# A top-2 expert layer behind gated cross-attention: the first 128 rows of each expert by one-hot products in place of a scatter and a fetch

### What does this kernel compute?

```python
x = x + tanh(g_xattn) * cross_attention(layernorm(x), ctx)      # 16 heads, x: (2, 512, 128), ctx: (2, 32, 128)
xt = layernorm(x).reshape(-1, 128)                              # 1024 tokens
logits = xt @ Wg.T                                              # 8 experts
topk_logits, topk_idx = top_k(logits, 2)
w = softmax(topk_logits)
h = gelu(einsum('th,ehi->tei', xt, W1) + b1)                    # inner size 512, exact gelu
o = einsum('tei,eih->teh', h, W2) + b2
x = x + tanh(g_ffn) * sum over the two chosen experts of w * o
```

### What was edited?

The static blocks no longer read `sent`. VectorE compares a row of lane numbers with each token's rank, for each expert, which makes one-hot matrices; TensorE multiplies the rows by them and sums over the eight token tiles, so that the static blocks' inputs arrive turned in two banks. A second set of small products tells which token each lane holds, for the scatter of the results. Scatters to `sent` remain, for the spare blocks alone. The gate weight is left out of the rows and of the copy of a block's result, and is applied per token at the end. GpSimd splits the weights of seven experts in place of four, all seven ring loads are issued ahead of the rows, and of the 71 filler products 60 are left out. The cast of the second bias and its low half move to an earlier place, among the attention of batch 0.

```diff
@@ -50,13 +50,13 @@
     NB = E + SPARE
     RING = 7
     SENT = (8, 6, 2)
-    EARLY = 4
     CAP = B * N
     CHUNKS = CAP // P
-    RW = D + 2
-    ID_AT, GATE_AT = D, D + 1
-    ON_DVE = (4, 5, 6, 7)
-    ON_POOL = (0, 1, 2, 3)
+    RW = D + 1
+    ID_AT = D
+    A = E // 2
+    ON_DVE = (7,)
+    ON_POOL = (0, 1, 2, 3, 4, 5, 6)
     W1_HI, W1_LO, W2_HI, W2_LO, B2_AT, B1_AT = 0, I, 2 * I, 3 * I, 4 * I, 4 * I + D
     WR = B1_AT + 2 * C
...
@@ -271,10 +290,13 @@
         zT_bank = [[bank[2], bank[3]], half_bank]
         route_bank = bank[6]
         up_bank = [bank[2], bank[3], bank[7]]
-        turn_bank = [bank[4], bank[0]]
-        down_bank = [bank[5], bank[1]]
-
-        TURNS = [tuple(range(j, min(j + 2, NB))) for j in range(0, NB, 2)]
+        spread_bank = [bank[4], bank[5]]
+        turn_bank = [bank[4], bank[5]]
+        down_bank = [bank[0], bank[1]]
+        told_bank = [bank[7], bank[6]]
+        TOLD_AT = 256
+
+        TURNS = [tuple(range(j, min(j + 2, SPARE))) for j in range(0, SPARE, 2)]
...
             first = []
             for j in range(RING):
                 first.append(spare(j))
-                if j < EARLY:
-                    load_spare(j, first[j])
+                load_spare(j, first[j])
             for part, stores in enumerate(SENT):
                 sp.wait_ge(scattered[part], 16 * stores)
             for j in range(RING):
                 spare_rows(j, first[j])
-            for j in range(EARLY, RING):
-                load_spare(j, first[j])
             for j in range(RING, SPARE):
                 v = spare(j)
                 spare_rows(j, v)
...
@@ -474,14 +500,17 @@
             gp.tensor_tensor(v_lo[:, :, :, :].rearrange("p b g c -> p (b g) c"), v_, v_hi,
                              ALU.subtract).then_inc(v_done, 1)
 
-            pool.wait_ge(p_lo_done, G)
             split_weights(0)
             split_weights(1)
-            split_weights(2, 0)
+            pool.wait_ge(p_lo_done, G)
+            split_weights(2)
+            split_weights(3)
+            split_weights(4, 0)
             rstd_of(2)
-            split_weights(2, 1)
+            split_weights(4, 1)
             pool.wait_ge(p_lo_done, 2 * G)
-            split_weights(3)
+            split_weights(5)
+            split_weights(6)
 
             def scatter(b, part, *tiles):
...
+            scatter(0, 0, *places[0:1])
             rstd_of(3)
-            scatter(0, 0, *places[3:])
+            scatter(0, 0, *places[1:])
             scatter(1, 1, *places[0:6])
             scatter(1, 2, *places[6:])
 
-            for n in range(NB):
+            pool.wait_ge(goes_done, 1)
+            for n in range(E):
                 pool.wait_ge(o_kept, n + 1)
-                gp.indirect_dma_start(made, bass.IndirectOffsetOnAxis(ap=z_rows[:, n, ID_AT:ID_AT + 1], axis=0),
+                gp.indirect_dma_start(made, bass.IndirectOffsetOnAxis(ap=goes_to[:, n:n + 1], axis=0),
                                       o_blk[:, n, :], None).then_inc(put, 16)
+            for j in range(SPARE):
+                pool.wait_ge(o_kept, E + j + 1)
+                gp.indirect_dma_start(made, bass.IndirectOffsetOnAxis(ap=z_rows[:, j, ID_AT:ID_AT + 1], axis=0),
+                                      o_blk[:, E + j, :], None).then_inc(put, 16)
 
         @block.scalar
...
@@ -572,14 +605,19 @@
                 act.wait_ge(rows_done, b + 1)
                 ac.copy(rows_h[:, b, :, 1, 0:2 * D], rows_h[:, b, :, 0, 0:2 * D]).then_inc(rows_twice, 1)
 
+            def first_high(half):
+
+                act.wait_ge(spread_ps, half + 1)
+                ac.copy(zT_first[:, half * A:(half + 1) * A, 0, :],
+                        spread_bank[half][:, :].rearrange("p (e l) -> p e l", e=A)).then_inc(first_hi, 1)
...
@@ -641,9 +683,9 @@
             ac.copy(wall_e[:, :, B1_AT:B1_AT + 2 * C].bitcast(F32),
                     smallT[:, R_B1:R_B1 + E * C].rearrange("p (e c) -> p e c", e=E)).then_inc(b1_done, 1)
             weights_high(3)
-            weights_high(4)
             bias_columns(1)
             o_high(0)
+            weights_high(4)
             weights_high(5, 0)
             max_rows(1)
             act.wait_ge(bias_col_done, 2)
@@ -655,32 +697,23 @@
             for g in range(1, G):
                 p_high(1, g)
             rows_again(0)
-            router_tanh(0)
-            o_high(1)
             weights_high(5, 1)
             weights_high(6)
             weights_high(7)
-            act.wait_ge(ld_b2, 32)
-            act.wait_ge(route_consts, 10)
-            ac.activation(wall_e[0:B2_ROWS, :, B2_AT:B2_AT + D], b2_sb[:, :, :], ACT.Copy,
-                          scale=B2_SCALE).then_inc(b2_hi_done, 1)
+            router_tanh(0)
+            o_high(1)
             z_whole()
             rows_again(1)
             router_tanh(1)
             ac.activation(gelu_first[:, :], ones[:, 0:1], ACT.Gelu)
-            for part, stores in enumerate(SENT):
-                act.wait_ge(scattered[part], 16 * stores)
-            for m in range(E // 2):
-                act.dma_start(z_rows[:, 2 * m:2 * m + 2, :],
-                              sent.rearrange("(e r) c -> r e c", e=E)[0:P, 2 * m:2 * m + 2, :]).then_inc(z_got[m], 16)
-            keep_turned(0)
-            gelus(0)
-            keep_turned(1)
-            gelus(1)
-            for n in range(2, NB):
+            first_high(0)
+            for n in range(3):
+                gelus(n)
+            first_high(1)
+            for n in range(3, NB):
                 gelus(n)
                 for m, blocks in enumerate(TURNS):
-                    if m >= 2 and blocks[0] == n + 2:
+                    if E + blocks[0] == n + 2:
                         keep_turned(m)
             act.wait_ge(put, 16 * NB)
...
+                pe.wait_ge(rows_done, b + 1)
+                pe.wait_ge(at_lane_done[b][half], t + 1)
+                for h in range(2):
+                    t_ = te.matmul(spread_bank[half][:, :], rows_h[:, b, t, 0, h * D:(h + 1) * D],
+                                   at_lane[b][:, t, half * A:(half + 1) * A, :].rearrange("p e l -> p (e l)"),
+                                   start=(b == 0 and t == 0 and h == 0), stop=(b == B - 1 and t == T - 1 and h == 1),
+                                   skip_group_check=True)
+                if b == B - 1 and t == T - 1:
+                    t_.then_inc(spread_ps, 1)
+
+            def tell(b, half):
+
+                if b:
+                    pe.wait_ge(told_last, 1)
+                    pe.wait_ge(ranks_read, 1)
+                else:
+                    pe.wait_ge(told_early, 1)
+                for e in range(half * A, (half + 1) * A):
+                    for t in range(T):
+                        t_ = te.matmul(told_bank[b][:, TOLD_AT + 2 * e:TOLD_AT + 2 * e + 2], at_lane[b][:, t, e, :],
+                                       tells[:, b, t, e, :], start=(t == 0), stop=(t == T - 1), skip_group_check=True)
+                t_.then_inc(told_ps, 1)
+
             def turn(m):
 
-                if m >= 2:
+                if m < 2:
+                    pe.wait_ge(first_lo, m + 1)
+                else:
                     pe.wait_ge(turn_done, m - 1)
-                elif m == 1:
...
@@ -872,7 +930,14 @@
 
             def up(n):
 
-                pe.wait_ge(turn_done, n // 2 + 1)
+                if n < E:
+                    pe.wait_ge(first_lo, n // A + 1)
+                    z = zT_first[:, n]
+                else:
+                    pe.wait_ge(turn_done, (n - E) // 2 + 1)
+                    z = zT_spare[:, n - E]
+                if n == 2:
+                    pe.wait_ge(told_kept, 1)
                 if n >= 3:
 
...
@@ -990,25 +1055,38 @@
             ranks(0)
             transpose_halves(1, half_bank, o32, o_done, oT_ps)
             attention_out(1)
-            stay_warm(6)
+            spread(0, 0, 0)
+            spread(0, 0, 1)
             transpose_halves(1, zT_bank[1], zln, zln_done, zT_ps)
+            spread(0, 1, 0)
+            spread(0, 1, 1)
             router(1)
-            stay_warm(4)
+            spread(0, 2, 0)
+            spread(0, 2, 1)
             ranks(1)
-            stay_warm(36)
-            pe.wait_ge(scattered[1], 16 * 6)
-            stay_warm(14)
-            turn(0)
+            spread(0, 3, 0)
+            spread(0, 3, 1)
+            for t in range(T):
+                spread(1, t, 0)
+            for half in range(2):
+                tell(0, half)
             up(0)
-            turn(1)
             up(1)
+            tell(1, 0)
+            spread(1, 0, 1)
             for n in range(NB):
                 for m, blocks in enumerate(TURNS):
-                    if m >= 2 and blocks[0] == n + 3:
+                    if E + blocks[0] == n + 3:
                         turn(m)
                 if n + 2 < NB:
                     up(n + 2)
                 down(n)
+                if n == 0:
+                    spread(1, 1, 1)
```

(170 more changed lines are left out.)

48 lines of the change are left out of this document (27 added, 21 removed).

### Where does the old version spend its time?

One profiled execution on the slowest core, in us unless ns is written; L12 is line 12 of the kernel. 1 busy time (PEld: TensorE's weight loads), 2 busy tenths in 40 slices (PEclk: granted clock), 3 DMA queues, 4 the chain that ended last, 5 costly groups with the idle time before them and its releaser, 6 DMA issues.

```text
span 140.3 us, 2803 instructions
## 1 busy us (share of the span) xinstructions
PE 100.2 (71%) x973; PEld 63.0 (45%) x973; DVE 91.5 (65%) x249; ACT 63.6 (45%) x168; POOL 69.2 (49%) x101
## 2 busy tenths in 40 slices
PE   5999999857773559289991936979999399874000
PEld 2432552234222434153430305969988289863000
DVE  3799986568969988457891002858777757784043
ACT  3143575683287047144000007959777385960000
POOL 7364950079780637883887100255555535556100
PEclk9999968999999555955999699999999999999655
DMA  3599999990000001011115996861147899412274
GB/s 103 145 284 326 336 345 380 378 345 18 2 0 0 5 2 38 19 57 38 43 40 191 362 278 148 341 218 40 42 183 236 332 342 344 187 40 61 28 290 150
DMA packets 16141, 23.55 MB, mean 168 GB/s; under 512 B 1698, under 2 KB 9613, under 8 KB 16127
## 3 DMA queue, kind: packets, MB, share of 16 engines
q1 hardware_dynamic: 13278, 19.58, 41.2%
q0 software_dynamic: 1248, 2.57, 5.8%
q10 hardware_dynamic: 1600, 1.22, 2.8%
HBM read 7.62 MB, written 7.36 MB: 107 GB/s over the span
## 4 chain that ended last, share of the span: by engine, by line
PE 37%; DVE 16%; POOL 16%; DMA 12%; issue 9%; ACT 5%; SPq 1%; POOLq 0%; DVEq 0%; ACTq 0%
PE bank L700 8%; PE bank L698 8%; POOL sent L494 7%; PE bank L699 6%; DMA z_rows<-sent 5%; POOL wall L459 4%; DMA sent<-rows,slot 3%; DVE xln L1040 3%; DMA p_hi<-made 3%; PE bank L909 2%; ACT p L598 2%; POOL raw L456 2%; DVE p_lo L1104 2%; DMA made<-raw,z_rows 2%; PE bank L714 2%
## 5 line engine op out<-in xcount | busy, mean ns | idle before, releaser
L507 POOL DMA_INDIRECT made<-raw,z_rows x23 | 22.5, 978 | 30.3 <-DVE raw L1247 29.0
L909 PE MATMUL bank<-p_hi 128*128 128x512 f16 x71 | 22.5, 475 | 4.8 <-DMA sent<-rows,slot 3.2
L494 POOL DMA_INDIRECT sent<-rows,slot x16 | 17.6, 1097 | 8.6 <-DVE rows L1195 4.4
L598 ACT ACTIVATE p<-bank,spare_raw 128x128 f32<-128x128 f32 x60 | 17.2, 377 | 5.7 <-PE bank L700 5.6
L1236 DVE TENSOR_SCALAR p<-p 128x512 f16<-128x512 f32 x23 | 9.7, 421 | 14.7 <-ACT p L598 14.3
L1238 DVE SCALAR_TENSOR_TENSOR p<-p 128x512 f16<-128x512 f32 x23 | 15.9, 692 | 0.8
L582 ACT COPY raw<-bank 128x512 f16<-128x512 f16 (+1 forms) x12 | 7.0, 581 | 19.8 <-PE bank L865 19.8
L909 PEld LDWEIGHTS bank<-p_hi 128*128 128x128 f16 x71 | 7.9, 117 | 15.9 <-issue 6.3
L1247 DVE TENSOR_SCALAR raw<-bank,z_rows 128x128 f32<-128x128 f32 x23 | 8.0, 348 | 8.1 <-PE bank L700 8.0
L698 PE MATMUL bank<-spare_raw,p 128*128 128x128 f16 x60 | 10.9, 220 | 1.9 <-DVE p L1238 1.5
L456 POOL TENSOR_SCALAR raw<-raw 128x512 f32<-128x512 f32 x8 | 5.0, 619 | 13.5 <-DVE p_lo L1104 13.5
(11 more groups left out here) (213 smaller groups left out, 280.9 us busy)
## 6 DMA issues: line engine op xcount, KB each, us to landing
spare_raw<-wall SPq DMA_DIRECT2D x15, 546.0 KB, 4.5
sent<-z_rows SPq DMA_DIRECT2D x1, 4160.0 KB, 16.1
raw<-L_ffn_W SPq DMA_DIRECT2D x16, 256.0 KB, 5.7
z_rows<-sent SPq DMA_DIRECT2D x15, 65.0 KB, 2.1
z_rows<-sent ACTq DMA_DIRECT2D x4, 130.0 KB, 3.2
x_sb<-x SPq DMA_DIRECT2D x2, 256.0 KB, 2.8
p_hi<-made SPq DMA_DIRECT2D x2, 256.0 KB, 4.0
p_hi<-made ACTq DMA_DIRECT2D x2, 256.0 KB, 4.2
```

The lines of the kernel that those rows point to most:

```text
L494: gp.indirect_dma_start(sent, bass.IndirectOffsetOnAxis(ap=slot[:, b, t, k:k + 1], axis=0), rows[:, b, t, k, :], None).then_inc(scattered[ ...
L507: gp.indirect_dma_start(made, bass.IndirectOffsetOnAxis(ap=z_rows[:, n, ID_AT:ID_AT + 1], axis=0), o_blk[:, n, :], None).then_inc(put, 16)
L598: ac.activation(h32[n % 3][:, c, :], up_bank[n % 3][:, c * P:(c + 1) * P], ACT.Gelu, bias=bias, scale=1.0 / W_SCALE).then_inc(gelu_done, 1)
L909: te.matmul(bank[7][:, :], warm[:, 0:P], warm[:, :], start=True, stop=True)
```

### What were the times without the change?

| what | value |
|---|---|
| median of 3 runs | 143.96 us (142.88 to 144.26) |
| the profiled execution | 142.01 us, its span 140.3 us |
| PE busy | 100.2 us (71%), weight loads 63.0 |
| DVE busy | 91.5 us (65%) |
| ACT busy | 63.6 us (45%) |
| POOL busy | 69.2 us (49%) |
| chain that ended last, by engine | PE 37%, DVE 16%, POOL 16%, DMA 12%, issue 9%, ACT 5% |
| its largest lines | PE L700 8%, L698 8%, POOL sent L494 7%, PE L699 6%, DMA z_rows<-sent 5% |

### What was expected?

Block 0 was taken to wait on a round trip through memory, then blocks paced by VectorE and its exchanges at about 1.75 us each. Terms -12 +4 +0.5 +0.8 = -6.7 us gave 137.3 us, range 133.5 to 141.5.

### Did it help?

The kernel now needs 5.7% more time.

| | before | changed |
|---|---|---|
| median | 143.47 us (141.98 to 146.05, 10 runs) | 153.55 us (151.04 to 155.58, 10 runs) |
| ratio | | 1.057, 95% interval 1.050 to 1.064 |
| profiled execution, its span | 142.01 us, 140.3 us | 152.1 us, 150.0 us |

The kernel became 5.7% slower, where a time 4.6% shorter was forecast. Executions of one and the same kernel spread with the granted clock of TensorE (in a later series the kernel before ran from 142.2 us at 0.896 to 151.3 us at 0.797), so every ratio compares the fast executions of the two kernels alone (the medians of all lie 7.0% apart), and the experiments are judged by that ratio on the same chip and by their traces.

The account below looks back on a forecast made before the run.

Parts of the forecast that it names:

- the trip through memory: Before block 0: scatters and row fetch no longer awaited, so block 0 can start near 72.5 us, 12 us earlier.
- gave back 5.3: Terms set against the 12 us gain: +4, +0.5 and +0.8 us, the last for per-token weighting.
- The comparisons: Routing on VectorE: sixteen comparisons of 128x512, 0.69 us each, those for batch 0 mostly fitting idle time.
- about 4 us of extra VectorE work: Static blocks: about 5 us more VectorE work, 4 not hidden, leaving a lead of about 8 us at the eighth block.
- at most 1 us is lost: Spare blocks: rows queue behind seven weight loads until about 91.5 us, just when block 8 wants them.
- ready near 79: List of the spare blocks: listed near 79 us instead of 68.
- The price of 10.6 us for seven loads: Spare blocks' weights: seven loads of 546 KB at 359 GB/s take 10.6 us.
- batch 1's last choice: Routing: the last choice comes at about 64.4 us, delayed some 1.5 us by batch 0's leftovers.
- Applying the weights per token: End of the kernel: four operations on 128x128 for each one on 128x512 add about 0.8 us.
- The counter-case named in the forecast: Static blocks at half clock without fillers, late list stalling 5 us, 1 us more per block: 146 us; slower outcome 0.05.
- the 4.5 allowed: Static blocks and spare rows: the +4 and +0.5 us entered in the forecast's sum.

### Why was the prediction wrong?

The forecast gained 12 us by taking the static blocks off the trip through memory and gave back 5.3. In the traces the trip went (10.45 us less), but the static blocks took 10.9 us more, the routing ahead of them came 7.05 us later, and with 2.2 us behind the static blocks the changed kernel's trace is 9.7 us longer.

**Right: the trip through memory was on the path, and its removal was worth about what was said.** From the places of batch 1 to the first gelu (the first work on a block's up products) the kernel before took 20.2 us and the changed one 9.8. The comparisons were priced at 0.69 us and took 0.68.

**Wrong, the main step: the static blocks were counted as normal blocks with about 4 us of extra VectorE work, and they lost 10.9 us.** From the first gelu to the copy of block 7's result the time went from 16.5 to 27.4 us, which takes back all of the 10.45 us that the removal gave. Two waits that the forecast did not have overlap in that stretch: a hold on TensorE's completions, and the late rows of the spare blocks.

The hold: GpSimd's scatters for batch 1 once ran under TensorE's filler products, which feed nothing. The change puts live blocks under them. While GpSimd issues indirect stores one behind the other, completions of TensorE's products arrive microseconds after their recorded end. ScalarE's timeline in the changed kernel shows the first ("remote" is a release whose semaphore moved when no recorded instruction ended):

```profile
76.09 0.58 ACT L611 CAST zT_first<-bank 128x512 f16<-128x512 f32 x1 [2.96 <-issue]
82.19 1.14 ACT L636 ACTIVATE p<-bank,turned 128x128 f32<-128x128 f32 x4 [5.51 <-remote]
```

Block 0's products are recorded as done at 78.3; their semaphore arrives at 82.16, block 1's 6 us late at 85.04, a microsecond after the last scatter's end at 84.0. With batch 1's scatters alone moved behind block 0, the same gelu started 0.9 us behind its input (the low half, which VectorE makes last) instead of 4.8, and the hold came back under the moved scatters, 8.5 us long for one group of products and 9.1 us for another. That shows the run of scatters as what brings on the hold. It does not show what the hold costs: with it only moved, the kernel took 152.93 us, as long as before, and no run took it away. Nor is the way shown, nor whether the products themselves or only their signals are late.

A second hold has the same look: in the changed kernel four stores of results, back to back because their targets are known only at 94.4, end at 99.4, and block 4's down products, recorded as done at 96.4, are signalled at 100.4. This one was not moved by an experiment. Small holds are in the kernel before too: block 4's up products there are recorded as done at 91.1 and signalled at 92.75, while result stores run, so its pace of 1.75 us a block already had some of this in it. A fetch of code is no likely cause: a 16 KB packet of the instruction queue (q8) falls at 76.6 us in the changed kernel, but with the scatters moved one falls at 75.1, and no completion from 75.7 to 85.8 is late.

**Wrong: "at most 1 us is lost" on the spare rows.** TensorE waited 6.6 us for them, and this wait, not the second hold, is on the chain that ended last. The forecast had the list of the spare blocks (which expert each one serves) ready near 79; it came at 87.2, because the routing was later and because VectorE takes its work in order and had the split of block 0's hidden values, itself held until 83.8, in front of it. Seven weight loads then occupied the sync queue for 9.5 us, and the rows of the first two spare blocks were issued only behind them. With the rows sent ahead of the loads the kernel took 149.98 us, 1.027 of the kernel before in place of 1.057: this is the one part of the loss that an experiment took back with an interval beside it. The price of 10.6 us for seven loads was near the 9.5. Sizing this by transfer alone was not the mistake; starting it from a list that hung on the first gelu was.

**Wrong: batch 1's last choice was put some 1.5 us later, and the places came 7.05 us later.** Only the two traces divide it; no run does it cleanly. By 21 us, before any work that the change adds had run on VectorE, ScalarE or TensorE, 2.1 us are there: TensorE's full clock began at 10.0 us instead of 4.8. That late start stands in six of the seven traces of the changed kernel and its variants and in neither of two traces without one-hot products; why is not shown. By 44 us it is 3.8. In that stretch GpSimd's first weight splits, which the change starts earlier, meet VectorE's splits of the probabilities (both timelines):

```profile
25.46 0.80 POOL L482 TENSOR_SCALAR raw<-raw 128x512 f32<-128x512 f32 x1
26.34 1.47 POOL L485 TENSOR_TENSOR wall<-raw,wall 128x512 f16<-128x512 f32 x1
...
24.39 1.40 DVE L1178 CAST p_hi<-p 128x512 f16<-128x512 f32 x1 [0.53 <-ACT p L583]
25.81 2.54 DVE L1182 TENSOR_TENSOR p_lo<-p,p_hi 128x512 f16<-128x512 f32 x2
```

Two subtractions take 2.54 us that took 0.69 each, and the cast 1.40 for 0.43. The Trainium skill (SBUF — State Buffer, "Who interferes with whom") says that a VectorE instruction with two SBUF inputs contends with a GpSimd instruction that reads SBUF, and calls the port pair that they share an exclusive lock; the two subtractions of this trace agree with it. The remaining 3.2 us come between 44 and 72.4 us, where batch 0's comparisons (two of them, 1.3 us, between batch 1's logits and its choice), a weight split and the one-hot products stand between the steps of batch 1's routing. The forecast priced only these, at 1.5 us.

**A small miss: the end.** Applying the weights per token was sized at 0.8 us; the stretch from the last copy to the end grew by 1.7. Four groups of four 128x128 operations take 1.13 us each, where one operation on 128x512 took 0.69.

**The counter-case named in the forecast, a half clock through the static blocks and a late list, had the list right and the clock in part.** In the blocks the clock was full from 74.8 to 81.6 and fell to half at 81.7, after TensorE had stood, and again at 98.7, in the wait for the rows; there it follows the waits. It adds to the loss: at half clock a 128-column product is spaced 107 ns, at full clock 55. Its share was not measured alone. Ahead of the blocks it was half without a break from 47.5 to 74.8 us, where the kernel before had full clock from 56.0 to 59.4 and again from 66.2. The counter-case's sum was also short: -6.7 us with 5 for the stall and 8 for eight blocks is +6.3, which makes 150.3 us and not 146.

Set against the forecast of -6.7 us, the trace's +9.7 us is made up about so, as an estimate from the marks of the two traces: routing 5.5 us later than assumed (7.05 less 1.5), the hold on block 0 about 4 (4.8 us from low half to gelu, less the 0.9 seen with GpSimd idle), the static blocks 6.4 (10.9 less the 4.5 allowed), the end 0.9; these give 16.8, and 16.4 are to be explained. The 6.4 hold the wait for the rows, further holds and the half clock, which overlap: with the wait for the rows taken away by making the list early, the static blocks still took 22.1 us in place of 27.4, and the span of the trace was 3 us shorter. What would be left without the holds stays open.

### What carries over to other kernels?

A long wait that is filled with dummy products can hide what runs beside it. Before live work is put in such a stretch, ask what GpSimd and the queues do in it: here the scatters showed no cost under 512-column products that feed nothing, and held groups of 128-column and 2-column products that feed the blocks by up to 9.1 us. And when an engine that works in order makes a small value others need (here a list of 15 numbers), place it ahead of anything that waits on another engine.

### What did the runs show of the hardware?

- Completions of TensorE's products were signalled up to 9.1 us after their recorded end while GpSimd issued indirect stores back to back (0.96 us each, 0.3 us apart), and within 0.1 us in a stretch where GpSimd was idle. The hold is seen with the DMA engines nearly idle (share 0.16 to 0.18 at 75 to 85 us of the changed kernel), so it does not need a loaded DMA.
- Some groups escape under the same stores: the router's products in fp32, the one-hot products with 512 columns, and the first group of block products where no small products stood ahead of it, all signalled within 0.12 us. Why is open.
- In the same stretches products inside one group, which wait for no semaphore, started after idle gaps of up to 1.35 us for which nothing is recorded. The Trainium skill (SBUF — State Buffer, "Who interferes with whom") says "PE and ACT never wait on anyone"; it speaks of ports, and by it alone no delay would be expected here, so the measurement decides for the completion as a whole.
- Recorded ends of products can run ahead of what their consumers see. Where the profile gives a wait of 5.5 us to "remote" on a kernel of one core, the arrival of the semaphore is the number to trust.
